# Retention: the normalisation of the next sub moves to VectorE, the copies of the state move behind ScalarE's second series of copies

## What was changed

The normalisation of the sub four ahead, on ScalarE three operations (minus mean times reciprocal deviation in two small ones, then the scaling of 128x1024), becomes one VectorE operation, subtract and multiply, that stands after the masking of the second half of the scores. The two copies of the state on ScalarE stand after its second series of copies instead of ahead of it. ScalarE no longer waits for its own second exponent-of-logarithm operation.

```diff
@@ ScalarE
-                do(e.activation(out=var, in_=var, func=AF.Exp, scale=np.float32(-0.5)), "rs")
-            if sub_ok(n):
-                do(e.activation(out=sm1[:], in_=m[:, 0:1], func=AF.Copy, scale=m[:, 1:2]), "aa")
-                do(e.activation(out=sm1[:], in_=sm1[:], func=AF.Copy, scale=np.float32(-1.0)), "aa")
-                if n >= 2:
-                    e.wait_ge(S["xT"], 2 * (n // 2))
-                do(e.activation(out=hrs[n % 2][:], in_=hs[n % NH][:], func=AF.Identity,
-                                scale=m[:, 1:2], bias=sm1[:]), "n2")
+                do.go(e.activation(out=var, in_=var, func=AF.Exp, scale=np.float32(-0.5)), "rs")
+            for j in range(NCH):
+                if tile_ok(tau):
+                    if k == 0:
+                        evict(tv(kf[p])[:, j, :], TT, AF.Identity, bias=fm("bk")[:, j:j + 1])
+                    else:
+                        if j == 0 and tau >= 2:
+                            e.wait_ge(S["gt"], 2 * (tau - 1))
+                        evict(tv(gf[p])[:, j, :], TT, AF.Silu, bias=fm("bg")[:, j:j + 1])
             n = s - 1
             if sub_ok(n) and n + 1 < NSUB:
                 e.wait_ge(S["G"], n + 1)
...
                         out=Gbd[rows, :].rearrange("p (j c) -> p j c", c=128)[:, :, 64 * hh:64 * (hh + 1)],
                         in_=G[rows, :].rearrange("p (j c) -> p j c", c=64), func=AF.Copy), "Gb")
-            for j in range(NCH):
-                if tile_ok(tau):
...
@@ VectorE, after masked(s, 1)
+            n = s + 4
+            if sub_ok(n):
+                m = mv[:, 4 * ((s - 1) % 2):4 * ((s - 1) % 2 + 1)]
+                e.wait_ge(S["rs"], n + 2)
+                if n >= 2:
+                    e.wait_ge(S["xT"], 2 * (n // 2))
+                do.go(e.tensor_scalar(out=hrs[n % 2][:], in0=hs[n % NH][:], scalar1=m[:, 0:1],
+                                      scalar2=m[:, 1:2], op0=ALU.subtract, op1=ALU.mult), "n2")
```

More of the change, by code:

```diff
@@ L328, in build @@
     mv = sb("r_mv", [128, 2 * 4], F32, p1s)
-    sm1 = sb("r_sm1", [128, 1], F32, p1s)
     gst = sb("r_gst", [128, 6 * 16], F32, p1s)
@@ L555, in p1_act @@
             n = s + 4
-            m = mv[:, 4 * ((s - 1) % 2):4 * ((s - 1) % 2 + 1)]
             if sub_ok(n) or sub_ok(n + 1):
-                var = m.rearrange("p (a b) -> p a b", b=2)[:, :, 1]
+                var = mv[:, 4 * ((s - 1) % 2):4 * ((s - 1) % 2 + 1)].rearrange("p (a b) -> p a b", b=2)[:, :, 1]
                 if sub_ok(n + 1):
```

## The computation

```python
h   = _layernorm(x) * (1 + ca) + sa
xn  = _ln(h, norm1_w, norm1_b)
q, k, v = xn @ wq + bq, xn @ wk + bk, xn @ wv + bv          # per head
scores  = einsum('bhnd,bhmd->bhnm', q, k) * hd ** -0.5
ret     = einsum('bhnm,bhmd->bhnd', scores * Dmat, v)       # Dmat: decay gamma**(n-m), causal
gn      = (ret - mean) / sqrt(var + EPS) * gn_w + gn_b      # per head
h       = h + (silu(xn @ wg + bg) * gn) @ wo + bo
```

## Where the time went without the edit

| what | value |
|---|---|
| time, median of 3 runs | 3956.62 us (3949.07 to 3964.53) |
| profiled execution | 3955.44 us, span of the slowest core 3953.8 us |
| TensorE (PE) busy over the span | 3380.1 us, 85% |
| VectorE (DVE) busy | 1806.5 us, 46% |
| ScalarE (ACT) busy | 1293.1 us, 33% |
| stretch of retention, 300 to 1100 us: PE, DVE, ACT busy | 684.87, 486.13, 475.69 us of 800 |
| granted TensorE clock in that stretch | 0.91 |

### One profiled run, no edit

How to read it: one execution, slowest core, us unless ns; L and a number is a source line. 1 busy time by engine, 2 the same in 40 slices (tenths; PEclk the granted TensorE clock), 3 DMA queues, 4 the chain that set the end, 5 groups by cost and what they waited for, 6 DMA issues and landing times. The chain is left out here.

```text
span 3953.8 us, 65847 instructions; the slowest of 8 cores (3932.0 to 3953.8 us)
## 1 busy us (share of the span) xinstructions
PE 3380.1 (85%) x24577; PEld 1766.4 (45%) x24832; DVE 1806.5 (46%) x2622; ACT 1293.1 (33%) x2633; POOL 254.8 (6%) x134
## 2 busy tenths in 40 slices
PE   5578888888868999999998488788757999999998
PEld 2255555555534444444443244444433444444443
DVE  1145665666553333333332566666543444444443
ACT  0046555655632111221110566556522110111100
POOL 0000000000000000000000101111000111011111
PEclk8778999989988999999999576666768999999999
DMA  9700111011077333122325211221019110111110
GB/s 225 185 28 33 38 38 38 34 38 38 24 130 130 86 86 86 47 55 70 86 64 99 68 44 53 68 66 55 28 41 179 64 64 27 38 64 64 64 43 33
DMA packets 113698, 269.23 MB, mean 68 GB/s; under 512 B 12710, under 2 KB 23974, under 8 KB 113388
## 3 DMA queue, kind: packets, MB, share of 16 engines
q1 hardware_dynamic: 74444, 202.03, 16.6%
q0 software_dynamic: 32608, 50.38, 8.5%
q10 hardware_dynamic: 6336, 12.58, 1.0%
HBM read 246.14 MB, written 69.21 MB: 80 GB/s over the span
## 5 line engine op out<-in xcount | busy, mean ns | idle before, releaser
L1486 DVE SCALAR_TENSOR_TENSOR acc<-pb,gate,acc 128x512 f32<-128x512 f32 x512 | 384.2, 750 | 509.6 <-PE pb L1421 509.6
L417 PE MATMUL pb<-r_xnT,wbig 128*128 128x256 bf16 x3072 | 420.8, 302 | 125.1 <-ACT r_gf L522 57.5
L1421 PE MATMUL pb<-we_sb,h2T 128*128 128x512 bf16 x1995 | 457.7, 389 | 3.9 <-issue 1.4
L860 PE MATMUL pb<-xt,wbig 128*128 128x512 bf16 x2007 | 442.5, 380 | 4.3 <-ACT xt L890 2.2
L1421 PE MATMUL pb<-wbig,h2T 128*128 128x512 bf16 x2014 | 443.9, 380 | 2.0 <-issue 0.2
L417 PEld LDWEIGHTS pb<-r_xnT,wbig 128*128 128x128 bf16 x3072 | 316.3, 108 | 221.9 <-issue 144.5
L903 ACT ACTIVATE su<-pb,v_cuv 128x512 bf16<-128x512 f32 x176 | 121.0, 687 | 648.9 <-PE pb L860 648.8
L844 PE MATMUL pb<-wout_sb,s_bf 128*128 128x512 bf16 x1376 | 312.9, 381 | 16.0 <-DVE xo L955 10.3
L942 DVE SCALAR_TENSOR_TENSOR s_bf<-pb,v_cuv,su 128x512 bf16<-128x512 f32 x176 | 132.1, 750 | 405.6 <-PE pb L860 371.6
L1421 PEld LDWEIGHTS pb<-we_sb,h2T 128*128 128x128 bf16 x2048 | 204.0, 100 | 252.6 <-issue 22.1
L860 PEld LDWEIGHTS pb<-xt,wbig 128*128 128x128 bf16 x2048 | 200.1, 98 | 244.5 <-issue 5.7
(11 more groups left out here) (192 smaller groups left out, 3988.2 us busy)
## 6 DMA issues: line engine op xcount, KB each, us to landing
r_xs<-x SPq DMA_DIRECT2D x32, 512.0 KB, 3.7
xb_s<-r_hs SPq DMA_DIRECT2D x32, 512.0 KB, 2.8
xb<-xb_s SPq DMA_DIRECT2D x32, 512.0 KB, 9.5
xr<-x SPq DMA_DIRECT2D x64, 256.0 KB, 3.9
xo<-xb_s SPq DMA_DIRECT2D x64, 256.0 KB, 4.8
x_s<-xo SPq DMA_DIRECT2D x64, 256.0 KB, 3.5
x1b<-x_s SPq DMA_DIRECT2D x32, 512.0 KB, 4.2
xf_s<-hb SPq DMA_DIRECT2D x32, 512.0 KB, 5.0
```

The costliest lines, as they stand in the source:

```text
L417: mm = e.matmul(bank[:, 0:TT], wv_[key][:, kc, 128 * j:128 * (j + 1)], xv[:, kc, :], start=(kc == 0), stop=(kc == NCH - 1))
L860: mm = e.matmul(pb[2 * (j % 2) + ug][:, 0:TT2], strips[j // 2][:, kc, 256 * (j % 2) + 128 * ug:256 * (j % 2) + 128 * (ug + 1)], xt2v[:, kc ...
L1421: mm = e.matmul(pb[n % 6][:, 0:512], hv[:, kc, 128 * i:128 * (i + 1)], wev[x][:, kc, 512 * hf:512 * (hf + 1)], start=(kc == 0), stop=(kc = ...
L1486: do.go(e.scalar_tensor_tensor(out=a, in0=pb[n % 6][:, 0:512], scalar=gates[m % 2][:, 8 * i + x:8 * i + x + 1], in1=a, op0=ALU.mult, op1=A ...
```

## A guess before measuring

TensorE was taken to set the pace in retention, stalled once per slot behind ScalarE. A gain of at most 154 us, less 25 us given back, left 129 us: 3830 us, range 3795 to 3875.

## Measured

New time over old: 0.9672, so faster.

The changed kernel takes 0.9672 of the time before (95% interval 0.9612 to 0.9733). Disturbed executions are left out of that comparison; the two that count took 3820.38 and 3833.91 us, against 3949.07 to 3964.53 us before. The profiled execution took 3833.91 us, with a span of 3832.2 us on its slowest core.

What follows compares the result with a forecast made beforehand.

Steps and rivals of the forecast that it cites:

- The clock term: Retention's second projection series: the wait also costs clock (0.75 and 0.87 granted); with it the gain is at most 5.5 us per slot.
- the bare wait of 3.5 us per slot: Retention, second projection series: TensorE stands still behind ScalarE's first copy, 97.8 us over 28 slots.
- The deduction of 25 us: Retention: taken off for VectorE holding TensorE up and for state's copies delaying transposed activations, up to 1.28 us every second slot.
- a bound of 154 us: Retention: most the change can gain over 28 slots, with 64 matmuls per second series in 7.6 us.
- The other side: Retention: VectorE's late row sums delay ScalarE's first series, TensorE waits 3.5 us plus 1.24 us per slot; about 3990 us; slower 0.03.

## Afterwards

### Why the prediction was right

The prediction was 3830 us, 129 us less than before; 0.9672 of 3956.62 us is 3827 us.

**The main cause is a wait that went, and the clock that came back with it.** In every slot from 329 to 1057 us TensorE stood still for 3.35 to 4.05 us in its second series of projections, because the third group needs the PSUM bank of the first, and ScalarE had the normalisation of the next sub and the copies of the state to do before it copied that group out. The change leaves no such wait in even slots and 1.12 us in odd ones. A pair of slots (an even and an odd one, 256 tokens) took 58.0 us before and 48.4 us after. The sum closes for the pair shown: its waits fall from 3.63 + 3.77 = 7.4 us to 1.1 us, 6.3 us; the clock gives 4.0 us (8.03 + 6.75 us for the two runs of 48 matmuls before, 5.4 us each after); 0.6 us are lost again in the odd slot; 6.3 + 4.0 - 0.6 = 9.7 us, against 9.6 measured. Over some 14 pairs that is about 135 us; on six of the eight cores the whole of retention got 138 to 147 us shorter.

**The clock term was right.** The prediction put the gain above the bare wait of 3.5 us per slot because the matmuls behind it ran slowly (granted clock 0.75 and 0.87 over the two second series). A kernel that kept ScalarE's long queue and only filled TensorE's wait with repeated matmuls took 54.0 us per pair, 4.0 us less than before, and 0.9850 of the time; its granted clock over the stretch was 0.99, before 0.91. So some two fifths of the gain (4.0 of 9.6 us) is clock. The Trainium skill, in "TensorE: Matmul & The Clock Gate", section "HAM oscillation — how this bites in real kernels", describes a loop whose waits let the clock fall in each pass; the trace agrees, with 48 matmuls in 8.03 us behind the wait of an odd slot before and 5.40 us after.

**Which part did it.** With the normalisation alone moved to VectorE a pair took 49.2 us, 8.8 of the 9.6 us. With the state's copies alone moved behind the second series it took 54.7 us, 3.4 us. The two don't add up, since each works on the same wait: the first alone cuts it to 1.03 us in even and 1.45 us in odd slots, and behind those the clock is full; the second alone leaves about 2.1 and 2.5 us, and behind many of those it still falls. On top of the first, moving the state's copies pays only in even slots, where the last 1.03 us go. In odd slots the wait falls by 0.33 us, from 1.45 to 1.12 us, and 0.58 us come back at the transposes behind the state's copies. Moving the copies in even slots alone was not tried.

**The deduction of 25 us was right in size and wrong in its reasons.** The prediction took 25 us off a bound of 154 us, both second series without a wait and at the pace of the first series. It was put down to VectorE, which with almost no idle time left should hold TensorE up now and then, and to the state's copies ahead of the transposed activations, up to 1.28 us in every second slot. VectorE cost nothing that the slots show: with its new operation done twice, eight slots took 193.5 us, the same as with it done once. Its work was also over-sized, at 1.24 us where it takes 0.81 us. The state's copies cost 0.58 us per odd slot, an estimated 8 us over 14. The term that was left out is ScalarE's table load of 1.28 us ahead of the gate copies: it stood in the trace of before (at 646.42 us), behind the operations that were moved, and by the trace after it keeps 1.12 us of wait per odd slot, an estimated 16 us over 14; no run took the load away. So the second series of an odd slot still takes 8.4 us (641.55 to 649.99) where the bound had 7.6 us, and 8 + 16 = 24 us stand in place of the 25. The bound itself was some 10 us low (an estimate): it priced 64 matmuls at 5.68 us per 48, and they run at 5.40. These errors partly cancel, and the 17 us that the slowest core of the profiled execution lost to its clock belong to no term, so the agreement to 3 us is partly luck.

**The other side did not come.** VectorE's row sums, which gate ScalarE's first series, were feared to become late enough to give the wait back there. TensorE's waits for the q copies, the first series of even slots, add up to 8.1 us over 29 slots after, and to 11.9 us over 28 before; waits for the v copies, that of odd slots, are in neither list.

### What to carry to other kernels

When an engine waits in a ring of two PSUM banks, look at what its partner has queued between two series of copies: work whose result is not needed for many microseconds may go to another engine with idle time, or behind the copies. Price such a wait with the pace of the matmuls behind it, not only by its own length; here the slow matmuls were worth more than half as much as the wait itself. And when operations ahead of a wait are taken out, look in the trace for what stands next in that queue, such as a table load, before taking the whole wait as the gain.

### What the runs showed of the hardware

What the clock cost behind a wait did not follow from the length of the wait alone. In this loop waits of 1.0 to 1.5 us left 48 matmuls at 5.4 us. Behind waits of 2.06 us they took 5.41 us in some slots and 6.9 to 7.0 us in others of the same run, with the state's copies moved alone. The 7.03 us behind 2.06 us stand with that experiment; 54 us earlier in the same run:

```profile
544.42 5.41 PE L417 MATMUL pb<-r_xnT,wbig 128*128 128x256 bf16 x48 [2.06 <-ACT r_kf L522]
```

In the kernel before, the same wait of 3.35 us was followed by 6.82 to 6.89 us in the even slots from 445 to 620 us, and by 7.82 to 8.21 us in those from 736 to 1028 us:

```profile
445.87 6.89 PE L417 MATMUL pb<-r_xnT,wbig 128*128 128x256 bf16 x48 [3.35 <-ACT r_kf L522]
...
911.33 7.95 PE L417 MATMUL pb<-r_xnT,wbig 128*128 128x256 bf16 x48 [3.35 <-ACT r_kf L522]
```

What else decides it was not tried.

One core can have a lower clock than another in the same execution and the same program, without being less busy. After the change, by windows, core 2 and core 4 over the same early stretch:

```profile
core 2: us, PE busy (x) PEld busy (x) DVE busy (x) ACT busy (x) POOL busy (x), PEclk, DMA share, GB/s
270.00:500.00 230.00, 217.65 (x1803) 141.33 (x1813) 162.36 (x261) 132.16 (x296) 0.00 (x0) 0.86 0.11 37
```

```profile
core 4: us, PE busy (x) PEld busy (x) DVE busy (x) ACT busy (x) POOL busy (x), PEclk, DMA share, GB/s
270.00:500.00 230.00, 212.72 (x1956) 142.26 (x1968) 174.38 (x279) 147.16 (x333) 0.00 (x0) 0.99 0.11 40
```

Core 2 is as busy, at a granted clock of 0.86 instead of 0.99, and runs 1803 matmuls where core 4 runs 1956. Core 3 has 0.86 as well over this stretch, cores 0 and 1 of the same die have 0.99. Six early slots of core 2 took 487.6 - 325.5 = 162.1 us; six slots at 24.2 us each, the later pace, are 145 us. These 17 us helped to make it the slowest core of the execution and hid as much of the gain on it. What made the clock lower there was not tried.
